# The norm between two layers of products: bf16 rows to their blocks, eight block products, late rows for the last sum

## The diff under test

The chunks are no longer stored when they are normed: the subtraction writes bf16 straight into the four right blocks, through one view of the whole area, and four buffers take the loads by turns. The right sums come after all chunks. The first gate unit is done as eight plain block products per chunk into four banks, and Silu reads these banks. The rows for `part_d` are read again from `res1_d`, normed and stored one 128-row block at a time, one under each of the first 32 up units. The last x block of the first residual is loaded into a place that is free earlier. The norm's factor is found by logarithm and exponential (exp(-0.5 ln(v + eps))) and one Newton step, in place of reciprocal, square root and one Newton step; this holds for the last norm too. The left sums of the second unit are formed ahead of the norm's factors. The block of hidden rows `hc` has one buffer, before two.

```diff
+        x15 = at("x15", MC + 16384, (2, TOK), F32)
+        bcs, bcms = accq, accs
+        rb = [*r1b, at("rbt", STG + 34816, (2, TOK), F32), x32]
 ...
# SyncE
+                if v == HC - 1:
+                    s.wait_ge(S["pd"], pd_at(U2 - 1, 2))
+                    s.dma_start(out=x15, in_=xfm_t[:, tq_of(v)::HC, :]).then_inc(S["x15"], 16)
 ...
-            for c in range(2, HC + 2):
-                if c < HC:
-                    if c >= 3:
-                        s.wait_ge(S["xcast"], 4 * (c - 2))
-                        s.wait_ge(S[f"xst{(c + 1) % 3}"], 16 * (c // 3))
-                    s.dma_start(out=rb[(c + 1) % 3], in_=res1_t[:, c::HC, :]
-                                ).then_inc(S[f"rb{(c + 1) % 3}"], 16)
-                s.wait_ge(S["xsub"], 2 * (c - 1))
-                s.dma_start(out=part_t[:, c - 2::HC, :], in_=rb[(c - 1) % 3]
-                            ).then_inc(S[f"xst{(c - 1) % 3}"], 16)
+            for c in range(2, HC):
+                if c == 2:
+                    s.wait_ge(S["ev"], ev_at(U2))
+                if c == 3:
+                    s.wait_ge(S["aq"], 2 * HC - 2)
+                if c >= 4:
+                    s.wait_ge(S["xsub"], 2 * (c - 3))
+                v = c - 2
+                s.wait_ge(S[f"st1{v % 2}"], 16 * (v // 2 + 1))
+                s.dma_start(out=rb[c % 4], in_=res1_t[:, c::HC, :]).then_inc(S[f"rb{c % 4}"], 16)
             for j in range(FP):
+                if j < DC:
+                    if j:
+                        s.wait_ge(S["rst"], 16 * j)
+                    ...
+                    s.dma_start(out=xr, in_=res1_t[:, j, :]).then_inc(S["xr"], 16)
 ...
+                if j < DC:
+                    s.wait_ge(S["rsub"], j + 1)
+                    s.dma_start(out=part_t[:, j, :], in_=xr).then_inc(S["rst"], 16)
# TensorE
+                if u == U2:
+                    for c in range(HC):
+                        t.wait_ge(S["xsub"], 2 * c + 2)
+                        for m in range(2):
+                            for k in range(2):
+                                b = f"{m + 1}{k + 1}"
+                                if c == 0:
+                                    t.wait_ge(S[f"ra{b}{u % 2}"], ra_at(u))
+                                for n in range(2):
+                                    q = 2 * m + n
+                                    if c == 0 and k == 0:
+                                        wait_bank(t, 7 * u + q)
+                                    right = xc[{(0, 0): 2, (0, 1): 3, (1, 0): 4, (1, 1): 5}[k, n]]
+                                    mm = t.matmul(ps[(7 * u + q) % 8],
+                                                  raw[b][u % 2][:, c * 128:(c + 1) * 128],
+                                                  right[:, c, :], start=(c == 0 and k == 0),
+                                                  stop=(c == HC - 1 and k == 1))
+                                    if c == HC - 1 and k == 1:
+                                        mm.then_inc(S["pd"], 4 if q == 3 else 1)
+                    continue
# GpSimd, loads of the weights
+                if u == U2 + 2:
+                    g.wait_ge(S["pd"], 7 * (U2 + 1))
+                    for b in ("21", "22", "11", "12"):
+                        raw_load(g, u, b)
+                    continue
# ScalarE
-                a.activation(bcs[:, half(h)], bcms[:, half(h)], AF.Sqrt).then_inc(S["lna"], 1)
+                a.activation(tn[0][:, half(h)], accq[:, half(h)], AF.Ln, bias=epsa
+                             ).then_inc(S["lna"], 1)
+            for h in range(2):
+                a.wait_ge(S["lna"], 6 * ln + 3 + h)
+                a.activation(tn[0][:, half(h)], tn[0][:, half(h)], AF.Exp, scale=-0.5
+                             ).then_inc(S["lna"], 1)
-                        a.copy(xc[i][:, c, :], rb[(c + 1) % 3][:, m, half(n)]).then_inc(S["xcast"], 1)
+            for q, b in ((1, "12"), (3, "22"), (2, "21"), (0, "11")):
+                k = FP if b[0] == "2" else 0
+                a.wait_ge(S["pd"], 7 * (U2 + 1))
+                a.activation(sg[b], ps[(7 * U2 + q) % 8], AF.Silu, scale=gsa[:, k:k + 1]
+                             ).then_inc(S["silu"], 1)
# VectorE
+            for i in LEFT:
+                left_sum(v, i, U2 + 1)
             dve_norm(v, 0)
+            pairs = mcw.rearrange("p (i c w) -> p i c w", i=7, c=HC)
             for c in range(HC):
 ...
                 for q in range(2):
-                    x = rb[k][:, q, :]
                     v.wait_ge(S["xmul"], 2 * c + 1 + q)
-                    v.tensor_sub(x, x, bcms).then_inc(S["xsub"], 1)
-                if c and c % KG == 0:
-                    for i in RIGHT:
-                        right_sum(v, i, NTP + 1, c // KG - 1)
-            for i in RIGHT:
-                right_sum(v, i, NTP + 1, NG - 1)
+                    v.tensor_tensor(pairs[:, 1 + 2 * q:3 + 2 * q, c, :],
+                                    rb[k][:, q, :].rearrange("p (n w) -> p n w", n=2),
+                                    bcms.rearrange("p (n w) -> p n w", n=2), OP.subtract
+                                    ).then_inc(S["xsub"], 1)
+            for i in (1, 6, 3, 7, 4):
+                for gr in range(NG):
+                    right_sum(v, i, NTP + 1, gr)
-            for u in range(U2, U3):
+            for u in range(U2 + 1, U3):
 ...
+                if up and j < DC:
+                    v.wait_ge(S["xr"], 16 * (j + 1))
+                    v.tensor_mul(xr, xr, bcs).then_inc(S["rmul"], 1)
 ...
+                if up and j < DC:
+                    v.wait_ge(S["rmul"], j + 1)
+                    v.tensor_sub(xr, xr, bcms).then_inc(S["rsub"], 1)
```

More of the change, by code:

```diff
@@ L93, in build_nc @@
         MC, RAW, COMB, STG, CST = 0, 114688, 147456, 167936, 211200
-        xw = {i: at(f"xw{i}", MC + (i - 1) * 16384, (HC * 512,), BF16) for i in PROD}
+        mcw = at("mcw", MC, (7 * HC * 512,), BF16)
+        xw = {i: mcw[:, (i - 1) * HC * 512:i * HC * 512] for i in PROD}
         xc = {i: xw[i].rearrange("p (c w) -> p c w", c=HC) for i in PROD}
@@ L113, in build_nc @@
         r1b = [at(f"r1b{k}", STG + 16384 + k * 8192, (2, TOK), F32) for k in range(2)]
[L114 to L118, removed]
+        x15 = at("x15", MC + 16384, (2, TOK), F32)
+        tn = [at(f"tn{k}", MC + 6 * 16384 + 8192 + k * 4096, (TOK,), F32) for k in range(2)]
+        bcs, bcms = accq, accs
+        rb = [*r1b, at("rbt", STG + 34816, (2, TOK), F32), x32]
+        sg = {b: at(f"sg{b}", STG + 8192 + k * 2048, (NB,), F32)
               for k, b in enumerate(("21", "12", "22", "11"))}
-        hcb = [at(f"hcb{k}", STG + 8192 + k * 7168, (7, 512), BF16) for k in range(2)]
-        ua, ub = [at(n, STG + 22528 + k * 2048, (NB,), F32) for k, n in enumerate(("ua", "ub"))]
+        hc = at("hc", STG + 16384, (7, 512), BF16)
+        ua, ub = [at(n, STG + 23552 + k * 2048, (NB,), F32) for k, n in enumerate(("ua", "ub"))]
+        xr = at("xr", STG + 27648, (TOK,), F32)
         pt = [at(f"pt{k}", STG + 8192 + k * 8192, (2, TOK), F32) for k in range(NPT)]
@@ L136, in build_nc @@
         ones = at("ones", CST + 1088, (128,), F32)
+        epsa = at("epsa", CST + 1600, (1,), F32)
         ps = [stack.enter_context(nc.psum_tensor(f"ps{i}", [128, 512], F32)).ap()
@@ L147, in build_nc @@
         names += ["lnmm", "lna", "lnv"]
-        names += ["rb0", "rb1", "rb2", "xmul", "xsub", "xcast", "xst0", "xst1", "xst2"]
-        names += ["silu", "hm", "hsum", "hcast", "hst0", "hst1"]
+        names += ["x15", "rb0", "rb1", "rb2", "rb3", "xmul", "xsub"]
+        names += ["xr", "rmul", "rsub", "rst", "silu", "hm", "hsum", "hcast", "hst"]
         names += [f"hs{i}" for i in PROD]
@@ L162, in ev_at, with td_at @@
         def ev_at(u):
-            return 8 * u if u <= U3 else 8 * U3 + 12 * (u - U3)
+            if u > U3:
+                return ev_at(U3) + 12 * (u - U3)
+            return 8 * u if u <= U2 else 8 * (u - 1)
+        def td_at(u):
+            return 2 * u if u <= U2 else 2 * (u - 1)
         def ra_at(u):
@@ L170, in wc_at @@
         def wc_at(u):
-            return u + NG
+            return u + NG if u < U2 else u + NG - 1
         EV3 = {1: 2, 3: 4, 6: 5, 4: 7, 7: 8}
@@ L186, in wait_bank @@
                 t.wait_ge(S["ev"], ev_at(u) + EV4[i])
+            elif u == U2:
+                if k < 4:
+                    t.wait_ge(S["silu"], 4)
             elif i in TD3:
-                t.wait_ge(S["td"], 2 * u + TD3[i])
+                t.wait_ge(S["td"], td_at(u) + TD3[i])
             else:
@@ L200, in stored @@
         def stored(w, s):
-            for q in range(2):
-                w.wait_ge(S[f"hst{q}"], 16 * ((SEG[s + 1] + 1 - q) // 2))
+            w.wait_ge(S["hst"], 16 * SEG[s + 1])
         def raw_load(g, u, b):
@@ L287, in sp_program @@
             for v in range(HC):
-                if v:
-                    s.wait_ge(S["aq"], 2 * v)
-                s.dma_start(out=x32, in_=xfm_t[:, tq_of(v)::HC, :]).then_inc(S["x32"], 16)
```

(140 more changed lines are left out.)

13 lines of the change are left out of this document (3 added, 10 removed).

## The program it belongs to

```python
attn = jnp.einsum('ds,td->st', w1, w2) * sparse_mask          # 4096 x 4096
y = jax.nn.gelu(jnp.einsum('bds,st->bdt', x, attn) + b2, approximate=False)
x = layernorm(x + y)                                          # the norm between
gate = x @ (gate_w * gate_s).T                                # 4096 -> 11008
up = x @ (up_w * up_s).T
out = ((jax.nn.silu(gate) * up) @ (down_w * down_s).T)        # 11008 -> 4096
x = layernorm(x + out)                                        # the last norm
```

## Where the time went without the edit

| what | value |
|---|---|
| median of three runs | 5735.4 us |
| the profiled execution, its time and its span | 5706.62 us, 5705.1 us |
| busy, TensorE | 5167.9 us (91%) |
| busy, VectorE | 3392.3 us (59%) |
| busy, ScalarE | 529.7 us (9%) |
| the chain that ended last | TensorE 85%, DMA 9%, VectorE 2% |
| TensorE busy from 2250 to 2300 us | 12.00 us of 50 |
| TensorE busy from 2500 to 3000 us | 500.00 us of 500 |
| VectorE busy from 2500 to 3000 us | 292.11 us of 500 |

### One profiled run, no edit

How to read it: one execution, slowest core, us unless ns; L and a number is a source line. 1 busy time by engine, 2 the same in 40 slices (tenths; PEclk the granted TensorE clock), 3 DMA queues, 4 the chain that set the end, 5 groups by cost and what they waited for, 6 DMA issues and landing times.

```text
span 5705.1 us, 66525 instructions; the slowest of 8 cores (5676.5 to 5705.1 us)
## 1 busy us (share of the span) xinstructions
PE 5167.9 (91%) x23424; PEld 2309.7 (40%) x23424; DVE 3392.3 (59%) x4082; ACT 529.7 (9%) x794; POOL 504.9 (9%) x952
## 2 busy tenths in 40 slices
PE   6996997997997995599999999999999799998992
PEld 2442442442443442144444444444444344443441
DVE  4554555555555777755555555555555465565888
ACT  0000000000000222211111111111111000000000
POOL 1001001001001000000000000000000000010000
PEclk8998998998998997699999999999999999998996
DMA  9999999999998546755555555555555888889875
GB/s 167 154 153 155 151 151 153 154 155 159 154 148 156 174 171 156 205 103 105 106 105 107 108 107 106 108 108 108 106 105 104 215 192 207 205 188 236 182 168 214
DMA packets 311874, 857.21 MB, mean 150 GB/s; under 512 B 22016, under 2 KB 136320, under 8 KB 300672
## 3 DMA queue, kind: packets, MB, share of 16 engines
q0 software_dynamic: 142656, 480.31, 50.8%
q1 hardware_dynamic: 152048, 308.68, 20.8%
q10 hardware_dynamic: 16848, 63.97, 2.8%
HBM read 1129.04 MB, written 170.52 MB: 228 GB/s over the span
## 4 chain that ended last, share of the span: by engine, by line
PE 85%; DMA 9%; DVE 2%; issue 2%; another core or an unknown queue 1%; POOL 0%; DVEq 0%; ACT 0%; SPq 0%; ACTq 0%; POOLq 0%
PE ps L412 85%; DMA xw<-w2l 3%; DMA hsb<-hs_d 2%; DMA part_d<-r1b 1%; DMA raw<-w1l 1%; DMA xw<-xfm 1%; DMA pt<-part_d 1%; DMA part_d<-x 1%; DVE ob L857 1%; DVE xw L557 0%; DVE comb L541 0%; DMA x<-xfm 0%; POOL xw L223 0%; PE ps L390 0%
## 5 line engine op out<-in xcount | busy, mean ns | idle before, releaser
L412 PE MATMUL ps<-xw,comb 128*128 128x512 bf16 x13120 | 2908.6, 381 | 55.5 <-DMA xw<-w2l 44.8
L412 PEld LDWEIGHTS ps<-xw,comb 128*128 128x128 bf16 x13120 | 1285.6, 98 | 1624.7 <-issue 90.1
L541 DVE TENSOR_TENSOR comb<-raw,raw 128x2048 bf16<-128x2048 bf16 (+2 forms) x1065 | 1268.2, 1194 | 570.6 <-PE ps L412 362.7
L412 PE MATMUL ps<-xw,raw 128*128 128x512 bf16 x5248 | 1202.6, 383 | 114.6 <-DVE xw L557 114.6
L412 PE MATMUL ps<-hsb,comb 128*128 128x512 bf16 x3440 | 779.8, 386 | 61.6 <-DMA hsb<-hs_d 58.0
L412 PEld LDWEIGHTS ps<-xw,raw 128*128 128x128 bf16 x5248 | 516.9, 99 | 748.1 <-issue 140.0
L834 DVE SCALAR_TENSOR_TENSOR pt<-ps,dsa,pt 128x512 f32<-128x512 f32 x480 | 346.7, 747 | 386.7 <-PE ps L412 333.5
L412 PEld LDWEIGHTS ps<-hsb,comb 128*128 128x128 bf16 x3440 | 340.4, 99 | 486.2 <-issue 95.3
L412 PE MATMUL ps<-hsb,raw 128*128 128x512 bf16 x1376 | 320.0, 385 | 18.4 <-DMA hsb<-hs_d 18.4
L216 POOL DMA_DIRECT2D raw<-w1l x252 | 133.5, 535 | 1539.0 <-PE ps L412 1198.4
L434 ACT COPY t<-ps 128x512 f32<-128x512 f32 x166 | 97.2, 586 | 1527.4 <-PE ps L412 1499.3
(11 more groups left out here) (94 smaller groups left out, 2058.3 us busy)
## 6 DMA issues: line engine op xcount, KB each, us to landing
raw<-w1l POOLq DMA_DIRECT2D x252, 512.0 KB, 12.1
raw<-gwl POOLq DMA_DIRECT2D x172, 512.0 KB, 6.5
raw<-uwl POOLq DMA_DIRECT2D x172, 512.0 KB, 6.4
maskb<-maskl SPq DMA_DIRECT2D x64, 1024.0 KB, 11.5
raw<-dwl POOLq DMA_DIRECT2D x128, 448.0 KB, 8.8
pt<-part_d SPq DMA_DIRECT2D x48, 1024.0 KB, 7.1
part_d<-pt ACTq DMA_DIRECT2D x45, 1024.0 KB, 11.0
hs_d<-hcb SPq DMA_DIRECT2D x43, 896.0 KB, 7.2
```

The lines of the kernel that those rows point to most:

```text
L412: mm = t.matmul(ps[n % 8], left[i][:, k * 128:(k + 1) * 128], right[:, k, :], start=(k == 0), stop=(k == nk - 1))
L541: v.tensor_tensor(comb[i][:, 0:n], raw[b0][u % 2][:, 0:n], raw[b1][u % 2][:, 0:n], op).then_inc(S[f"wc{i}"], 1)
```

## Timing with the edit

The edit saved 1.4% of the run time.

The changed kernel takes 5632.31 us in the median of four runs (lowest 5626.25). Its time is 0.9855 of that of the kernel before, interval 0.9831 to 0.988, so some 83 us less of 5710, and inside 2%. The spans of the two profiled executions are 5705.1 and 5624.7 us.

What follows compares the result with a forecast made beforehand. TensorE was taken to wait 180 us around the norm, mostly for chunks held by stores. The second unit's start moved from 2390 to near 2319; with give-backs and the final norm, about 67 us off 5706 to 5710: 5643 us, 5618 to 5680.

Steps and rivals of the forecast that it cites:

- the 6 us given back at the second unit: Start of the second gate/up unit: product 4 waits some 4 us for the last right sums; a low clock may cost 2 us.
- the 4 us added to the chunks for the loads: Norm chunks: loads must bring 1 MB in 4.6 us, 228 GB/s against 205 measured, so 4 us were added.
- The tail: Between the last subtraction and the second unit: TensorE ends about 3 us behind, in place of 8.5.
- the factors: Norm factors ahead of the chunks: 3 us off with logarithm and exponential; five left sums in front may give 0.5 us back.
- the last norm: Final norm of the kernel: the new way to find the factor also saves 3 us there.
- the x load: Tail of the row sums ahead of the norm: the 9.5 us wait for the last x load all goes.
- The chunks: Sixteen norm chunks: without the stores, VectorE's four passes set 4.6 us a chunk, 74 us in place of 131.
- The late rows: Under gate and up: 64 added VectorE passes, 78 us, fit idle time; if they delayed evictions one for one, 5718 us.

## Review

### Why the prediction came out as it did

The main cause of the gain is that the wait for the stores of the normed chunks is gone from the norm: 40 to 48 us of some 83. With those stores alone left out of the kernel before, the sixteen chunks took 89.8 us in place of 130.2; with twelve of them put back into the changed kernel, 120.5 in place of 72.8. Another 17 us come from the right sums, which now follow the chunks. The rest is read from the traces and was not run alone: 7.8 us behind the last subtraction, 8.5 at the x load, 4.6 at the factors of this norm and 4.4 at those of the last, less 1.6 under gate and up.

- **The time.** Forecast 5643 us, 5618 to 5680; measured 5632.31. The sum was 67 us less; the spans of the two profiled executions differ by 80.4 us and the ratio 0.9855 (0.9831 to 0.988) makes some 83 us of 5710. The mechanism was right. What failed is the size of the sum, some 15 us short, and most of it in two terms: the 6 us given back at the second unit, of which 1.2 came, and the 4 us added to the chunks for the loads, of which none came. The tail, the factors and the last norm gave 2 to 3, 2 and 1.4 us more than said, the x load 1 us less.
- **What is given back at the second unit.** This step failed: it said that the sixth product of the unit (product 4) would wait some 4 us for the last right sums and that the clock might start low for 2 us. On the profiled core its sixteen matmuls took 4.35 us where others took 3.62, so 0.7 us (on two of the eight cores nothing), and 0.49 us went to Silu, which reads the banks that the next product needs. The clock was at 1.00 (2.4 GHz) from the unit's first product on, on every core. Part of the wait that was too large is the pace of the sums: twenty stand 1.14 us apart (22.79 us for all) while the mean time of one is 1.22, since neighbours overlap, which makes 1.6 us. The rest of the 4 us, and the 2 us of clock, were allowances that no row bore out.
- **The chunks.** Said: four VectorE passes, 4.6 us a chunk, 74 us in all, and 4 us more because loads at 228 GB/s seemed near what the stage could carry (205 measured). The passes were right; the 4 us for the loads are the other step that failed. Measured: 4.54 us a chunk, 72.8 us, no wait for a load. The 205 GB/s was no limit: it was the rate of a chain in which each step waited for the last. With twelve stores in the changed kernel, each waited for in turn, 236 GB/s were moved; the same bytes, each store waited for one chunk later, went at 320.
- **Behind the last subtraction.** Said: 3 us in place of 8.5. Measured: 1.9 in place of 9.7, so the 8.5 was read too low. The 1.9 holds on six cores, where the eight matmuls of the last chunk took 1.89 us, at full clock; on the other two they ran at half clock and it was 3.3. That was luck in part: among the chunks the clock went up and down, 0.78 in the mean of 50 us, and eight matmuls took 1.89 to 3.57 us on the profiled core.
- **The x load.** Said: all 9.5 us go. Measured on the profiled cores: a wait of 2.57 us is left; over the cores the piece fell from 18.2 to 9.7 us, 8.5 us.
- **The norms' factors.** Said: 3 us off each, less 0.5 for the left sums ahead of the first. Measured: 4.6 us off at the first norm, 4.4 at the last (22.0 to 17.5 us from the product with ones to the first output pass, medians over the cores). Logarithm and exponential took a single table load of 1.28 us, not two. The Trainium skill (ScalarE: Activation LUTs, Table sets: the hidden batching unit) says that both are in one set and need one load; the trace agrees.
- **The late rows.** The fear was that the 64 passes added under gate and up delay the evictions one for one, 78 us. From the second unit to down's first matmul it is 2073.6 us before and 2075.2 after, and 2074.2 in the kernel before with the stores alone left out, which has none of those passes. They cost some 1.6 us between the medians (the cores of one kernel lie up to 4 us apart), and that holds the waits of the second unit too: VectorE goes from 292.11 to 309.62 us busy of 500, and TensorE stays at 500.00.

### What to carry to other kernels

A steady period in the chain of waits that equals one transfer's landing time is a sign of a round trip in turn, and the GB/s of such a stretch need not be near the limit (here 205 to 236 in turn, 320 with one more transfer in flight): put one more transfer in flight, or take it away. What the pass of another engine costs depends on which resource holds the stretch: the right sums were free under the stores (the chunks before came some 9 us apart with or without them) and cost their full time, 17.0 us, once the stores were gone. So moving the sums alone would by these rows have given about nothing, and gains of two parts of a change need not add. Work that does not feed the next stage (here the rows for the last product) is best moved under a stage in which its engine has idle time; 64 passes of VectorE cost some 1.6 us there in place of their 78.

### What the runs showed of the hardware

With two 1 MB stores and a load in flight on each of the eight cores, a core moved 267 to 323 GB/s over the same 50 us; on the profiled one it was 320 with the DMA engines 0.99 busy, and transfers landed after 9.5 to 11 us in the median, against 8.4 to 8.6 us for a store beside one load and 5.0 us for loads alone. Stages of the same code, ahead of the part that was changed, ended up to 20 us apart between cores of one execution (2190.0 to 2210.5 us), so an effect of 10 us is seen in the stretch of the trace and not safely in the kernel's time.
